# Tile 7 of the tail loaded as int32 by the sync engine, its masks made from int32

### What does this kernel compute?

```python
# x0: int32 (1024, 12500), values 0 or 1;  W: float32 (12500, 16)
m = (x0 > 0).astype(W.dtype)
s = m @ W
q = m @ jnp.sum(W * W, axis=-1)
y = 0.5 * (jnp.sum(s * s, axis=-1) - q)      # (1024,)
```

### Which lines change?

The four loads of tile 7 move from GpSimd's queue to the sync engine's, and are no longer cast: x_last is int32 in SBUF. The sync engine issues them when the trunk's third load (of five) has landed. DVE's mask operation and its place in the order of the program are the same; it reads int32 instead of bf16.

```diff
--- before.py
+++ after.py
@@ -50,6 +50,8 @@
 TRUNK_PAIRS = TAIL // PAIR
 LAST_LOADS = [10, 6, 3, 2]
 
+LAST_AFTER = 2
+
 
 def build(nc: bass.Bass, x: bass.AP, W: bass.AP, out: bass.AP):
 
@@ -69,7 +71,7 @@
         x_half = [sb(f"x_half{h}", [P, HALF * BATCH], BF16) for h in range(2)]
         masks = sb("masks", [P, RING, PAIR * BATCH], BF16)
         x_trunk = sb("x_trunk", [P, TAIL * TRUNK], BF16)
-        x_last = sb("x_last", [P, TAIL * P], BF16)
+        x_last = sb("x_last", [P, TAIL * P], I32)
         mask_last = sb("mask_last", [P, TAIL * P], BF16)
         mask_left = sb("mask_left", [P, LEFT], BF16)
         w = sb("w", [P, ALL_CHUNKS, FACTORS], F32)
@@ -117,6 +119,13 @@
                 end += k * BATCH
                 sp.dma_start(x_plain[:, a:end], x[:, a:end]).then_inc(plain_loaded[n], 16)
                 a = end
+
+            sp.wait_ge(trunk_loaded[LAST_AFTER], 16)
+            c = 0
+            for n, k in enumerate(LAST_LOADS):
+                at = LEFT + MAIN * BATCH + TAIL * TRUNK + c * P
+                sp.dma_start(x_last[:, c * P:(c + k) * P], x[:, at:at + k * P]).then_inc(last_loaded[n], 16)
+                c += k
             sp.wait_ge(close_done, CLOSE_STEPS)
             sp.dma_start(out, y[:, :]).then_inc(out_stored, 16)
             sp.wait_ge(out_stored, 16)
@@ -146,11 +155,6 @@
                 at = LEFT + MAIN * BATCH + c * TRUNK
                 pool.dma_start(x_trunk[:, c * TRUNK:(c + k) * TRUNK],
                                x[:, at:at + k * TRUNK]).then_inc(trunk_loaded[n], 16)
-                c += k
-            c = 0
-            for n, k in enumerate(LAST_LOADS):
-                at = LEFT + MAIN * BATCH + TAIL * TRUNK + c * P
-                pool.dma_start(x_last[:, c * P:(c + k) * P], x[:, at:at + k * P]).then_inc(last_loaded[n], 16)
                 c += k
 
         @block.vector
```

### What did one profiled run look like?

One profiled execution on the slowest core, in us unless ns is written; L12 is line 12 of the kernel. 1 busy time (PEld: TensorE's weight loads), 2 busy tenths in 40 slices (PEclk: granted clock), 3 DMA queues, 4 the chain that ended last, 5 costly groups with the idle time before them and its releaser, 6 DMA issues.

```text
span 127.1 us, 1939 instructions
## 1 busy us (share of the span) xinstructions
PE 38.2 (30%) x792; PEld 32.9 (26%) x792; DVE 50.7 (40%) x71; POOL 7.8 (6%) x18
## 2 busy tenths in 40 slices
PE   0000015740008600058100284000970810815552
PEld 0000014630008500057100273000850800705441
DVE  0399979910017500068000482001751601532572
POOL 0000040000000100000100006900000000000000
PEclk9999999999999965557755559555586555555555
DMA  4999799797979797979797979697899999999980
GB/s 110 507 395 496 341 438 334 171 262 171 280 153 280 153 280 153 280 153 280 153 280 153 280 153 289 144 280 148 191 248 204 217 217 191 217 213 205 209 150 1
DMA packets 2594, 29.81 MB, mean 235 GB/s; under 512 B 416, under 2 KB 928, under 8 KB 1440
## 3 DMA queue, kind: packets, MB, share of 16 engines
q0 software_dynamic: 2016, 22.28, 82.9%
q1 hardware_dynamic: 576, 7.50, 14.3%
HBM read 52.06 MB, written 0.00 MB: 410 GB/s over the span
## 4 chain that ended last, share of the span: by engine, by line
DMA 82%; DVE 6%; PE 6%; issue 2%; POOL 2%; SPq 0%; DVEq 0%
DMA x_half<-x_dram 39%; DMA x_trunk<-x_dram 32%; DMA x_plain<-x_dram 11%; PE acc L269 6%; DVE masks L188 5%; POOL x_trunk L147 1%; DVE sums L239 1%; POOL x_half L129 0%; DVE mask_last L188 0%; SPq L114 0%; DVE sums L249 0%; DVE halves L262 0%; DVEq L212 0%; DVEq L61 0%
## 5 line engine op out<-in xcount | busy, mean ns | idle before, releaser
L269 PE MATMUL acc<-wq_parts,masks 128*128 x755 | 36.1, 213 | 66.6 <-DVE masks L188 65.9
L269 PEld LDWEIGHTS acc<-wq_parts,masks 128*128 128x128 bf16 x755 | 31.4, 114 | 71.3 <-issue 70.9
L188 DVE TENSOR_SCALAR masks<-x_half 128x2048 bf16<-128x2048 bf16 x32 | 21.7, 693 | 53.4 <-DMA x_half<-x_dram 49.2
L188 DVE TENSOR_SCALAR masks<-x_trunk 128x1792 bf16<-128x1792 bf16 (+1 forms) x11 | 6.4, 604 | 13.8 <-DMA x_trunk<-x_dram 12.9
L188 DVE TENSOR_SCALAR masks<-x_plain 128x2048 bf16<-128x2048 int32 x6 | 7.0, 1224 | 0.6 <-PE acc L269 0.6
L269 PE MATMUL acc<-wq_parts,mask_left 64*128 64x51 bf16 (+1 forms) x16 | 0.6, 216 | 18.4 <-DVE mask_left L188 18.4
L139 POOL DMA_DIRECT2D x_half<-x_dram x4 | 2.4, 593 | 58.1 <-DVE masks L188 42.5
L269 PEld LDWEIGHTS acc<-wq_parts,mask_left 64*128 64x128 bf16 (+1 forms) x16 | 0.4, 109 | 18.5 <-DVE wq_parts L185 18.4
L166 DVE CAST wq_parts<-w 128x1584 bf16<-128x1584 f32 x1 | 1.8, 1803 | 5.2 <-DMA w<-W_dram 5.2
L147 POOL DMA_DIRECT2D x_trunk<-x_dram x5 | 2.7, 557 | 0.0
L153 POOL DMA_DIRECT2D x_last<-x_dram x4 | 2.2, 602 | 0.0
(11 more groups left out here) (13 smaller groups left out, 3.2 us busy)
## 6 DMA issues: line engine op xcount, KB each, us to landing
x_half<-x_dram POOLq DMA_DIRECT2D x4, 3584.0 KB, 27.8
x_plain<-x_dram SPq DMA_DIRECT2D x1, 4480.0 KB, 14.6
x_plain<-x_dram SPq DMA_DIRECT2D x1, 2048.0 KB, 21.0
x_half<-x_dram POOLq DMA_DIRECT2D x1, 2048.0 KB, 20.5
x_trunk<-x_dram POOLq DMA_DIRECT2D x1, 1792.0 KB, 29.5
x_trunk<-x_dram POOLq DMA_DIRECT2D x1, 1344.0 KB, 34.8
x_trunk<-x_dram POOLq DMA_DIRECT2D x1, 896.0 KB, 38.6
w<-W_dram SPq DMA_DIRECT2D x1, 792.0 KB, 4.4
```

Of the source, the lines that this page charges most:

```text
L188: return nc.vector.tensor_scalar(dst, src, 0.0, None, ALU.is_gt)
L269: return nc.tensor.matmul(acc[:, j, 0:PARTS * COLS], mask, weights, start=start, stop=stop, skip_group_check=True)
```

### What were the times without the change?

| | |
|---|---|
| median of 3 runs | 129.26 us (129.11 to 129.28) |
| the profiled execution's own time | 129.02 us |
| its span in the profile | 127.1 us |
| busy: PE, PE weight load, DVE, POOL | 38.2, 32.9, 50.7, 7.8 us |
| mean granted TensorE clock | 0.718 |
| HBM read over the span | 52.06 MB, 410 GB/s |
| chain that ended last | DMA 82%, DVE 6%, PE 6%, issue 2%, POOL 2% |

### What was expected?

DMA was taken to set the pace in the last 10 us. Trunk delay 1.5 us plus masks 0.6 minus saved waiting 0.3 gave +1.8 us: 131.0 us, range 129.6 to 132.2 (slower 0.78, same 0.08, faster 0.14).

### What happened to the run time?

Run time stayed within half a per cent, up by 0.50%.

The changed kernel took 129.80 us (median of 18 runs) against 129.22 us for the kernel before (18 runs): ratio 1.0050, 95% interval 1.0032 to 1.0068. It is slower, by about a third of what was forecast, and less steady: seventeen of its runs lie between 129.08 and 130.68 us, those of the kernel before between 128.94 and 129.74, and the eighteenth, 131.50 us, was in a slower state and is left out of the ratio, which compares means.

A forecast was written before the change was run, and what follows sets the result against it.

The forecast's parts named there:

- a trunk delay of 1.5 us: Last two trunk loads: the new load halves their rate, so the last piece lands 1.2 to 1.8 us later; 1.5 taken.
- the work left to share: Trunk loads left at 117.5: 1.38 MB of reads, some 0.75 MB of it left when the new data first move.
- The start: Sync engine's new queue: its first data move about 1.5 us after 117.5, when the third trunk load landed.
- The evidence for sharing: Second x_plain load: landed 6.4 us after the first, against 5 by rate, with x_half loads begun beside it; so queues share.
- The masks: Tile 7's masks on DVE: int32 takes 1.6 us against 1.0 for bf16 over 2688 elements, +0.6 us.
- The saved wait: Tile 7's masks at the end: some 0.3 us of waiting for late loads is saved.
- a byte read costs nearly the same on either queue: DMA engines: a byte read costs nearly the same cast or unconverted, about 26 KB per us and engine, 415 GB/s in all.

### Why the forecast had the direction right and the size wrong

**Main cause, shown.** The changed kernel is 0.5% slower (129.80 against 129.22 us) because tile 7's data land some 0.4 us later from the sync engine's queue than they did behind the trunk on GpSimd's, and DVE's last masks wait for them: each of the four starts 0.02 to 0.03 us after its load lands. With the same queue, start and int32 masks but half the bytes, so that the data are there in time, the kernel took 129.22 us, ratio 0.9993 (0.9981 to 1.0006): nothing lost. With the late loads kept and the masks made from bf16, it still lost: ratio 1.0026 (1.0006 to 1.0045), and DVE stood 0.67 us before the first mask, waiting for x_last.

**The step that failed: a trunk delay of 1.5 us.** The forecast said that the new load would take half the engines' time from the last two trunk loads and put their landing off by 1.2 to 1.8 us. Measured, the delay is nil: from the third load's first mask to the fifth's is 3.27 us in both kernels. The mechanism of sharing exists. With the load begun one trunk load earlier the queues split the engines 53.0% to 49.7%, the fifth load's mask came 5.76 us after the third's, and the kernel took 132.27 us. The Trainium skill, page "DMA: Bandwidth & Descriptors", section "Issuing engines are not separate DMA queues", says that DMAs of different issuing engines run on the same 16 DMA engines and interleave; the 53.0% and 49.7% agree.

What was mis-sized is the work left to share. The forecast counted both remaining trunk loads, 1.38 MB of reads, as unread when the third was seen to land, and 0.75 MB as left when the new data began 1.5 us later. The start was sized well, though the forecast named no row for its 1.5 us: the new queue's first packet moved at 119.50, 1.7 us after its issue. But these are GpSimd's queue's rows of the changed kernel from 117.82 to 119.32 us, and, with the sync queue's, from 119.32 us to 124.9:

```profile
q0 software_dynamic: 143, 0.30, 105.4%
```

```profile
q1 hardware_dynamic: 576, 1.38, 67.9%
q0 software_dynamic: 58, 0.08, 7.6%
```

After 117.82 only 0.30 + 0.08 = 0.38 MB of trunk were still written, not the 0.69 MB of the two loads. The other 0.31 MB, 1.5 us of work at some 0.2 MB per us, had moved before the third load landed. A load lands with the last of the sixteen steps of its semaphore (the 16 in the kernel's then_inc). For the third load fifteen came between 116.50 and 116.94 us and the last at 117.80, 0.3 us after the load's last packet; the fourth load's first packet had begun at 116.16. So most of the queue was long on the next loads while its slowest part finished this one. At 119.32 there were 0.08 MB written left, 0.16 MB of reads instead of 0.75. The new load began just as the old queue ran dry, and had next to nothing to delay.

**The evidence for sharing was misread, too.** The forecast took it from the second x_plain load, which it had landing 6.4 us after the first instead of 5. (That is the difference of the two times to landing; the second load was issued 0.5 us later, so the landings are 6.9 us apart.) In the trace of the kernel before its data were not slowed: its last packet ended at 20.23 us, 4.9 us after the first load's last one, when the x_half loads had only just begun, and ten of its sixteen semaphore steps came by 20.49. The other six came after 22.4 us, and the sync queue shows six packets of 0.00 MB from 22 to 23 us. Packets of x_half, 2.13 us each, were running by then; that those six steps stood behind one such packet fits, and is not shown. The extra time is not halved bandwidth.

**The masks: size right, place wrong.** The forecast charged 0.6 us for int32. DVE did spend 2.0 us instead of 1.3 on the four masks, 0.7 more. But int32 alone, loaded on GpSimd's queue, made the kernel 129.38 us, ratio 1.0005 (0.9991 to 1.0019): the wider masks fill time in which DVE paused between loads. The Trainium skill, page "VectorE: DVE Perf Modes", section "Side-by-side: where the cycles go for N=2048 bf16", has for 2048 bf16 elements about 1224 ns at two per cycle and 693 ns at four; in the traces a mask of 2048 elements takes 1224 ns from int32, the first figure, and 693 ns from bf16, the second. It prices the mask and not its place on the path.

**The saved wait that saved nothing.** The forecast took off 0.3 us of waiting for late loads. DVE's idle before the four masks did fall, from 0.3 to 0.1 us, because longer masks fill the pauses. But the last mask still waits for the last load, and that lands 0.39 us later than before: this and 0.06 us more for the last mask are the 0.44 us that the trace shows behind the trunk, in place of the forecast's 1.5 + 0.6 - 0.3 = 1.8 us.

**Why they land later, as far as the traces go.** The same int32 rows took more of the DMA engines' time on the sync queue. First the changed kernel, then int32 on GpSimd's queue (stretch, its length, busy of PE, PEld, DVE and POOL, clock, DMA share, GB/s; shares add up the packets' recorded times and can pass 1.00):

```profile
120.00:121.00 1.00, 0.38 (x10) 0.24 (x7) 0.61 (x1) 0.00 (x0) 0.50 0.94 342
121.00:122.00 1.00, 1.00 (x20) 0.75 (x17) 0.39 (x1) 0.00 (x0) 0.50 0.98 363
122.00:123.00 1.00, 0.03 (x1) 0.00 (x0) 0.81 (x2) 0.00 (x0) 0.50 1.01 387
123.00:124.00 1.00, 0.10 (x3) 0.10 (x4) 0.98 (x3) 0.00 (x0) 0.50 0.60 213
```

```profile
120.00:121.00 1.00, 0.38 (x10) 0.25 (x8) 0.63 (x1) 0.00 (x0) 0.50 1.01 405
121.00:122.00 1.00, 0.99 (x21) 0.86 (x19) 0.39 (x1) 0.00 (x0) 0.50 1.03 429
122.00:123.00 1.00, 0.14 (x4) 0.00 (x0) 0.79 (x3) 0.00 (x0) 0.50 0.90 367
```

From 121 to 122 us the rate is 363 against 429 GB/s. At the hand-over, from 120 to 121 us, the engines are nearly full, 0.94 against 1.01. Added up over the traces' packets, tile 7's data took 60.1 us of engine time on the sync queue and 53.0 us on GpSimd's, 0.44 us more for each of 16 engines, about the lateness of the landings. So the forecast's premise that a byte read costs nearly the same on either queue was off by 13% here. Of the 0.44 us, 0.32 us lie in the first load's packets of 5 KB: their median is 196 ns on both queues, but 28 of the 128 took over 15% longer on the sync queue, up to 631 ns, and none more than 209 ns on GpSimd's. The rest goes with the number of packets, 512 against 272 for the same bytes.

The end is no more uneven on the sync queue in these two traces: the last load's sixteen semaphore steps spread over 1.35 us there and 1.26 us on GpSimd's queue. It can be: in the trace with the late loads and bf16 masks two of the sixteen steps of the first load came 0.7 us behind the others, and its landing was half a microsecond later than in the changed kernel.

What makes some packets slow was not tried and stays open. Both queues being busy is not enough: with the load begun one trunk load earlier none of the 5 KB packets took over 209 ns. Nor do the runs resolve whether the costs add up: int32 alone (0.0005) and late loads alone (0.0026) are less than the 0.0050 of both, within their intervals.

### What carries over to other kernels?

A load lands when its slowest part is done, while the rest of the queue is already on the next loads. So before you charge a new load for competing with another, read from the queue's own rows how many bytes that one still moves after the new load's first packet. Extra work on an engine that pauses for loads costs nothing until the pause is used up, so price it at its place on the path and not by its length. A load that is moved to another queue and must end last should be judged by its last landing there, and not by the rate of the old queue.

### What did the runs show of the hardware that was not expected?

- The third trunk load landed 0.3 us after its last packet, but 0.9 us after the fifteenth of its sixteen semaphore steps (116.94 and 117.80 us). When it landed, 0.38 MB of trunk were left to write where the two loads still to land hold 0.69 MB.
- The sync queue's first packet moved 1.7 us after its issue began (117.82 to 119.50 us) with the 16 engines busy; issued one trunk load earlier, it moved after 3.4 us (113.64 to 117.07 us).
- The same int32 rows of tile 7 took 60.1 us of engine time in 512 packets on the sync queue and 53.0 us in 272 packets on GpSimd's, and single 5 KB packets took up to 631 ns on the former and 209 ns on the latter.
